# Product of the slot softmax and the decay factor on VectorE instead of GpSimd, order kept

### Which function is being tuned?

```python
def step1(hk, t):
    q_t, k_t, s_t, g_t = t
    hk = hk * jnp.exp(g_t)[:, :, None, :] + k_t[..., :, None] * s_t[..., None, :]
    ok = jnp.einsum('bhk,bhkm->bhm', q_t, hk)
    return (hk, ok)
_, ok = jax.lax.scan(step1, hk0, (q, k, s, g))
qv = jax.nn.softmax(ok, axis=-1)            # 8 heads, 64 slots
def step2(hv, t):
    qv_t, s_t, v_t, g_t = t
    hv = hv * jnp.exp(g_t)[..., :, None] + s_t[..., :, None] * v_t[..., None, :]
    ov = jnp.einsum('bhm,bhmv->bhv', qv_t, hv)
    return (hv, ov)
_, ov = jax.lax.scan(step2, hv0, (qv, s, v, g))
```

### Which lines change?

The multiplication `thf = okE * E` goes from POOL to DVE, in DVE's `softmax` step, ahead of the sum. It signals the same semaphore. SCHEDULE is unchanged, so that DVE's `softmax` step keeps its place among DVE's other steps.

```diff
@@ VectorE, softmax(a, t)
                 L = lane[a]
                 dve.wait_ge(L.s_exp_ready, nth(turn[a], T, t + 1))
+                V.tensor_tensor(L.thf[:, t, :], L.okE[:, t, :], L.E[:, t, :], ALU.mult).then_inc(L.s_qe_ready, 1)
                 V.tensor_reduce(L.sm[:, t, :], L.okE[:, t, :].rearrange("p (h m) -> p h m", h=H), AX_X, ALU.add)\
                     .then_inc(L.s_sm_ready, 1)
@@ GpSimd
-            def softmax(a, t):
-
-                L = lane[a]
-                pool.wait_ge(L.s_exp_ready, nth(turn[a], T, t + 1))
-                P.tensor_tensor(L.thf[:, t, :], L.okE[:, t, :], L.E[:, t, :], ALU.mult).then_inc(L.s_qe_ready, 1)
-
@@ GpSimd, in_order
-                ("A", "proj"): proj, ("A", "gp"): gp, ("A", "dk"): dk, ("A", "vt"): vt, ("A", "softmax"): softmax, ("A", "ov"): ov,
+                ("A", "proj"): proj, ("A", "gp"): gp, ("A", "dk"): dk, ("A", "vt"): vt, ("A", "ov"): ov,
```

### What did one profiled run look like?

The page is one execution under the profiler, slowest core; times in us unless marked ns, Lnnn a source line. Parts: engine busy times, 40 slices in busy tenths (PEclk is TensorE's granted clock), DMA queues, the critical chain, the costliest instruction groups (busy, mean ns, idle before and its releaser), DMA issues.

```text
span 336.7 us, 7402 instructions; the slowest of 8 cores (328.9 to 336.7 us)
## 1 busy us (share of the span) xinstructions
PE 297.9 (88%) x3110; PEld 229.9 (68%) x3110; DVE 186.0 (55%) x516; ACT 144.1 (43%) x231; POOL 56.4 (17%) x86
## 2 busy tenths in 40 slices
PE   2968999859988947699999997999999999989993
PEld 2524655635756736258888897889988788977893
DVE  0427776565799317627826666976573553352043
ACT  1695222373225713607477411554245766305400
POOL 1505330510702303502003005010000111001001
PEclk9977999975999989659999999999999999999998
DMA  7972000120000341200000022230000000000000
GB/s 167 315 204 85 2 2 3 33 84 10 5 0 7 99 160 33 79 0 2 2 5 0 22 78 105 97 102 3 2 4 3 2 2 0 2 17 16 2 0 16
DMA packets 10522, 14.88 MB, mean 44 GB/s; under 512 B 588, under 2 KB 9356, under 8 KB 10036
## 3 DMA queue, kind: packets, MB, share of 16 engines
q1 hardware_dynamic: 10490, 14.42, 14.0%
HBM read 10.65 MB, written 0.52 MB: 33 GB/s over the span
## 4 chain that ended last, share of the span: by engine, by line
PE 77%; DVE 9%; ACT 6%; issue 3%; POOL 2%; DMA 1%; POOLq 0%; SPq 0%; DVEq 0%
PE ps L527 72%; DVE nmax_attn L1178 2%; ACT L1323 2%; DMA k_proj<-in_k_proj 1%; PE ps L682 1%; ACT arena L1343 1%; ACT arena L1344 1%; ACT arena L1339 1%; PE ps L631 1%; PE ps L862 1%; ACT arena L1341 1%; POOL arena L1563 1%; PE ps L886 1%; POOL arena L1490 1%; PE ps L640 0%
## 5 line engine op out<-in xcount | busy, mean ns | idle before, releaser
L527 PE MATMUL ps<-arena 64*64 64x64 f32 (+10 forms) x1856 | 119.5, 264 | 2.0 <-DVE arena L1000 1.2
L527 PEld LDWEIGHTS ps<-arena 64*64 64x64 f32 (+6 forms) x1856 | 100.1, 143 | 19.4 <-issue 12.1
L527 PE MATMUL ps<-nx2T,fc1s 128*128 128x256 f32 x256 | 63.8, 393 | 0.4 <-DVE acc L1275 0.4
L1464 ACT ACTIVATE arena<-ps 128x512 f32<-128x512 f32 x64 | 38.1, 598 | 41.2 <-PE ps L527 41.1
L527 PEld LDWEIGHTS ps<-nx2T,fc1s 128*128 128x128 f32 x256 | 46.0, 194 | 9.5 <-ACT arena L1464 2.5
L1275 DVE SCALAR_TENSOR_TENSOR acc<-ps,gatesm,acc 128x128 f32<-128x128 f32 x64 | 22.2, 349 | 43.9 <-PE ps L527 43.8
L527 PE MATMUL ps<-k_masks 128*128 128x256 bf16 (+1 forms) x96 | 29.7, 309 | 0.0
L527 PE MATMUL ps<-stack_attn 96*128 96x128 bf16 (+3 forms) x192 | 27.2, 246 | 1.7 <-DVE nmax_attn L1178 1.0
L1427 ACT ACTIVATE pT_attn<-ps 128x512 f32<-128x512 f32 x36 | 20.1, 598 | 15.3 <-PE ps L527 15.2
L1178 DVE TENSOR_REDUCE nmax_attn<-ps 128x2 f32<-128x512 f32 (+1 forms) x36 | 23.5, 686 | 3.2 <-PE ps L527 2.9
L527 PE MATMUL ps<-arena,k_gsa 128*32 128x128 f32 (+2 forms) x152 | 20.8, 372 | 4.9 <-DVE arena L1018 4.9
(11 more groups left out here) (221 smaller groups left out, 380.4 us busy)
## 6 DMA issues: line engine op xcount, KB each, us to landing
stack_attn<-parts_attn SPq DMA_DIRECT2D x18, 128.0 KB
fc1s<-in_fc SPq DMA_DIRECT2D x1, 2048.0 KB
arena<-in_fc SPq DMA_DIRECT2D x1, 2048.0 KB, 9.1
stack_attn<-in_k_stack SPq DMA_DIRECT2D x1, 1584.0 KB
arena<-in_k_stack SPq DMA_DIRECT2D x1, 1584.0 KB
arena<-arena SPq DMA_DIRECT2D x6, 128.0 KB
k_gsa<-in_k_gsa SPq DMA_DIRECT2D x1, 512.5 KB, 7.5
arena<-in_x_T SPq DMA_DIRECT2D x4, 128.0 KB, 4.1
```

Of the source, the lines that this page charges most:

```text
L527: return nc.tensor.matmul(o, l, r, start=start, stop=stop, skip_group_check=onto)
L1464: X.activation(hx[:, e, 2 * pair:2 * pair + 2, :].rearrange("p f n -> p (f n)"), bank[6 + (u + 1) % 2], ACT.Gelu)\
```

### What were the times without the change?

| | |
|---|---|
| time, median of 3 runs | 335.56 us (335.13 to 336.39) |
| the profiled execution | 338.51 us, span of its slowest core 336.7 us |
| spans of the 8 cores | 328.9 to 336.7 us |
| busy: PE, DVE, ACT, POOL | 297.9, 186.0, 144.1, 56.4 us (88, 55, 43, 17%) |
| chain that ended last: PE, DVE, ACT, issue, POOL | 77, 9, 6, 3, 2% |
| L1548, POOL, the product, 8 times | 10.2 us, 1276 ns each |
| L1060, DVE, the sum by head, 8 times | 681 ns each |

### What was predicted before the run?

The prediction took the chain of waits to lie on PE, then DVE's maximum reductions. Terms +1.6 +1.3 -0.2 = +2.7 us, less a little slack, took 335.56 to 338.1 us, range 335.9 to 340.0.

### What happened to the run time?

Change in run time: +1.0%.

The changed kernel took 338.66 us (median of 4 runs, 338.47 to 340.25) against 335.35 us (median of 4 runs, 334.95 to 336.39) of the kernel before. The ratio is 1.0103 with a 95% interval from 1.0069 to 1.0137: slower by about 1%, or 3.3 us. Runs in which the cores of one die (0 to 3 or 4 to 7) took over 1% longer than the others at a lower granted clock are left out of the times throughout, and where two or fewer were left, no ratio is given.

What follows compares the result with a forecast made beforehand.

Steps and rivals of the forecast that it cites:

- Its rival: Later PE idle stretches and short DVE gaps swallow the delays, leaving under 1 us, about 336.3 us; within 0.5%: 0.25.
- Sequence 1: DVE reaches tile 0's product behind the next tile's maximum and subtraction, so PE waits until about 87.95: +1.6 us.
- Sequence 2: Product and sum delay the sequence-1 multiply PE wants, +0.7; the second product delays L1114; together +1.3 us.
- Sequence 0: PE waited for POOL's product of tile 1 at 45.40; DVE would have it at about 44.6: -0.2 us.
- Sequence 3: Transposes come over 3 us after the sums, so nothing was taken.
- slack taking back the delay: Slack further on, behind the summed terms, may take a little of the +2.7 us back.

### Why was the prediction right in sum and wrong in three of its terms?

**The direction and the sum.** 338.1 us (335.9 to 340.0) was predicted, 338.66 us measured: 3.3 us more than the kernel before, where the terms of the prediction added to 2.7 us. Its rival, later slack that leaves under 1 us of the delay, didn't come about. That the sum is near is luck: the term for sequence 1 was too small by 1.9 us and that for sequence 2 too large by 1.1 us. That the kernel got slower, and where, is not.

**The main cause** of the slower kernel is VectorE's place for the product of sequence 1, tile 0, behind the next tile's maximum and subtraction. PE, which had waited 0 to 0.25 us there, stands 2.27 us. With only the products of sequence 1 back on GpSimd the kernel took 335.19 us against 335.21 us of the kernel before, ratio 0.9993 (0.9959 to 1.0028); with only them moved to VectorE it was 0.93% slower (0.58 to 1.27%). With that one product issued before the maximum of the next tile, all else on VectorE, the stretch around it was 2.79 us shorter. The prediction had this cause and the place.

**Sequence 1: +1.6 us predicted, +3.46 us measured** (mean of 8 cores, from the scaling of tile 1 to the last maximum reduction of the first attention, 14.29 before and 17.75 us after). The prediction let VectorE reach the product at 87.18, end it at 87.87, 0.69 us later, and let PE start at about 87.95. That took a pass of VectorE to last as long as in the trace before, and PE's work behind the wait to keep its pace. Both failed:

- Contention, 0.81 us. The freed GpSimd started its next multiply 0.1 us ahead of VectorE's product, and the product took 1.48 us. With GpSimd held back until the product was done, the product took 0.68 or 0.69 us on all cores and PE's wait fell from 2.27 to 1.47 us. Where the clock stayed up, the stretch was 15.34 us so (15.55 us on one core of three) and 16.15 us with the contention. The Trainium skill (GPSIMD Engine Reference, Specifications) says that GpSimd shares its SBUF interfaces with VectorE and contends with VectorE instructions that have two SBUF inputs; the trace agrees, since product and subtraction have two, and both were lengthened beside GpSimd.
- Clock, 1.60 us. After 2.27 us without matmuls the granted clock, 2.4 GHz until then, was down to 0.64 of it on average on the slowest core, partly at 1.2 GHz, and 112 matmuls took 4.1 to 4.9 us instead of 2.9 us, on 8 of 8 cores. With 16 additional transposes put into that wait the clock stayed up, the matmuls kept their pace, and the stretch was 16.15 us on every core; that kernel's time, 338.88 us, didn't show the gain. The Trainium skill (TensorE: Matmul & The Clock Gate, What's actually happening) says that the clock is set by how busy PE has been of late, with the two levels 1.2 and 2.4 GHz; these runs agree.
- The rest, 1.05 us (15.34 - 14.29), is what the sum of 1.6 us was meant for. PE's start itself came as forecast: with GpSimd held back, 2.78 us behind the scaling of tile 1, against 1.18 us on the core of the kernel before that the prediction read. But on five of the eight cores of the kernel before it lay at 1.55 or 1.56 us (1.43 on average over all eight), so the mean shift was 1.35 us. The other 0.30 us were taken back behind it: from PE's start to the last maximum reduction it took 12.86 us on average before and 12.56 us with GpSimd held back where the stretch was 15.34 us. Which gaps closed was not looked into.

**Sequence 2: +1.3 us predicted, +0.18 us measured** (stretch 12.65 before, 12.83 us after). The sum there added two products and left out what their leaving GpSimd gives back. Before, the subtraction ahead of them took 1.25 us beside GpSimd's product; after, 0.69 us. With only the products of sequence 1 on VectorE, and those of sequence 2 on GpSimd, it took 1.25 us again and the stretch 12.64 us. VectorE's passes in a row start 0.60 us apart (108.03 and 108.63 us in the changed kernel), so one product adds 0.60 and the subtraction gives back 0.56: from the scaling of tile 1, the multiply that PE waits for came 0.04 us later (108.27 - 105.06 = 3.21 before, 109.22 - 105.97 = 3.25 us after), not 0.7. The residual addition behind both products (L1114 before, L1115 after), for which PE waits, moved by 0.35 us, and PE's load behind it by 0.16 us (110.15 - 105.06 = 5.09 and 111.22 - 105.97 = 5.25 us). The lengthened subtraction stood in the trace before.

**Sequence 0: -0.2 us predicted, nothing measured.** The prediction took the 0.24 us ahead of PE's load, put down to GpSimd, for a wait for the product. It is 0.24 us in the changed kernel too, with the product done at 44.74 and the load at 45.55 us, and the distance to the matmul group before (44.01 to 45.40, 44.16 to 45.55) is 1.39 us in both.

**Sequence 3: nothing predicted, nothing measured.** From the first maximum reduction of the second attention to the last expert sum the median of the cores is 177.85 us before and 177.84 us after.

The terms measured add to 3.64 us (3.46 + 0.18); the mean span of the eight cores grew by 2.54 us and the times by 3.3 us. Most of the difference to the mean lies between the seventh exponential of the first attention and the first maximum reduction of the second, where the mean fell by 1.03 us (38.97 to 37.94). Whether that is slack taking back the delay, as the prediction allowed, isn't settled: the cores of one kernel differ there by more (35.82 to 41.54 us before), and PE stands 1.7 to 4.3 us at one place of it, in both kernels and by a different time from core to core, which no run explains.

### What carries over to other kernels?

When an operation changes its engine with the order kept, look first at when the new engine reaches it and who wants it: here the same two passes were worth +3.46 us at one place, +0.18 us at another and nothing that shows at the other two, and one earlier position took back 2.8 us. Then ask what the freed engine will start instead, beside whom; a neighbour can be lengthened (0.69 to 1.48 us) or relieved (1.25 to 0.69 us). A new wait on the matmul engine can cost more than its length, since the work behind it may run at half the clock: of the 3.46 us here, 1.60 were the clock.

### What did the runs show of the hardware that was not expected?

- VectorE's multiply of two SBUF operands of 128x512 f32 took 0.68 us alone and 1.48 us beside a GpSimd multiply of 128x384; the subtraction of the same size 1.25 us beside one of 128x512. VectorE's sum by head beside GpSimd's product, with one tensor input, stayed at 0.67 to 0.69 us in the kernel before. Both lengthened passes ended about 0.55 us behind the end of the GpSimd instruction that ran when they started (85.70 to 86.24, 107.20 to 107.76 us), so in these two what the contention cost went by how much of GpSimd's instruction was left.
- Behind idle time of PE of 1.47 us the granted clock was down on 5 of 8 cores, behind 2.27 us on 15 of 16 (two kernels). Why it stayed up on some with the same wait, no run shows. On the core where it didn't fall after 2.27 us, the stretch was 16.14 us against 17.62 to 18.58 us on the other seven of the same kernel.
- A gap of 0.24 us ahead of a weight load was put down to GpSimd in the kernel before, and the same gap stood there when the product had been done for 0.8 us.
